# Moving two casts and a table load within the in-order queues of a fused NNMF and transformer kernel

## What was changed

In `factorise`, ScalarE's cast of the ratio's high part moves ahead of the deviation's three functions within each step. VectorE's product of the first half of h moves, in the steps below the eighth, ahead of the normalisation. In `layers`, the load of the logarithm's and exponential's tables moves ahead of the output's cast.

```diff
             def step(st):
+                if (task := st.task(LAG_CONV)) is not None:
+                    n, turn, q = task
+                    act.wait_ge(ratio_halo[n % 2], 32 * (IMAGES // 2 * turn + n // 2) + 32)
+                    for k in range(2):
+                        if st.task(LAG_CONV + 1) is not None:
+                            act.wait_ge(S["update_ready"], 2 * st.task(LAG_CONV + 1)[2] + k + 1)
+                        act.activation(inner_half(ratio_hi, k), rows_of(half(ratio[:, n % 2], k)), ACT.Copy)\
+                            .then_inc(S["ratio_hi_ready"], 1)
                 if (n := st.first(AHEAD_STD)) is not None:
 ...
-                if (task := st.task(LAG_CONV)) is not None:
-                    (the same cast of ratio_hi)
 ...
+            def first_half_updated(st):
+                if (task := st.task(LAG_CONV)) is not None:
+                    n, _, q = task
+                    dve.wait_ge(S["update_ready"], 2 * q + 1)
+                    dve.tensor_tensor(half(h[0:CORE, n], 0), bank_half(UPDATE, 0), half(h[0:CORE, n], 0), ALU.mult)\
+                        .then_inc(S["first_u_ready"], 1)
+
             def step(st):
+                early = st.turns is None and st.s < IMAGES
 ...
+                if early:
+                    first_half_updated(st)
                 if (task := st.task(LAG_SUM)) is not None:
 ...
-                if (task := st.task(LAG_CONV)) is not None:
-                    (the same product)
+                if not early:
+                    first_half_updated(st)
 ...
                     for step in range(TAIL):
-                        round_out(step)
                         stds = any(chunk(step, stage) is not None for stage in (B_VAR, A_VAR, A_VAR2))
                         if stds and not log_exp_tables:
                             act.preload_act_table_set("natural_log_exp_and_others")
                             log_exp_tables = True
+                        round_out(step)
                         f_std(step)
```

## The computation

```python
def body(i, h):                                   # 25 times, for 8 images
    recon = conv_transpose2d(h, w, padding, groups)
    ratio = x / (recon + EPS)
    h = h * conv2d(ratio, w, padding, groups)
    h = h / (h.sum(axis=1, keepdims=True) + EPS)
    return h
...
x_norm = layernorm_cf(x, ln1_w, ln1_b)
x = x + nnmf_conv2d(jax.nn.relu(x_norm), w_nnmf)
...                                               # then, on tokens t of x:
h = jax.nn.gelu(h @ w1 + b1, approximate=False) @ w2 + b2
...
t = t + _L1_attn_ref(_ln_t(t), ...)               # linear attention, no softmax
t = t + _L1_ffn_ref(_ln_t(t), ...)                # quantised feed-forward
```

## Baseline

| what | value |
|---|---|
| median of 3 runs | 3296.51 us (3293.04 to 3298.33) |
| the profiled execution's own time | 3300.32 us |
| its span | 3298.6 us |
| TensorE (PE) busy | 3163.6 us, 96% |
| VectorE (DVE) busy | 2784.5 us, 84% |
| ScalarE (ACT) busy | 2176.9 us, 66% |
| GpSimd (POOL) busy | 1772.6 us, 54% |
| PE busy in 100 to 150 us | 43.08 of 50 us, granted clock 0.80 |
| PE busy in 400 to 600 us | 200.00 of 200 us, granted clock 1.00 |
| PE busy in 3000 to 3298 us | 258.57 of 298 us, granted clock 0.95 |

### Its profile

How to read it: one execution, slowest core, us unless ns; L and a number is a source line. 1 busy time by engine, 2 the same in 40 slices (tenths; PEclk the granted TensorE clock), 3 DMA queues, 4 the chain that set the end, 5 groups by cost and what they waited for, 6 DMA issues and landing times. The chain is left out here.

```text
span 3298.6 us, 48414 instructions
## 1 busy us (share of the span) xinstructions
PE 3163.6 (96%) x16286; PEld 2624.4 (80%) x16286; DVE 2784.5 (84%) x3432; ACT 2176.9 (66%) x3018; POOL 1772.6 (54%) x1194
## 2 busy tenths in 40 slices
PE   6899999999999999999999999999999999599987
PEld 3578888888888888888888888888888888365553
DVE  4689999989999999999998999999999999457776
ACT  3556666666666666666666666666666666499985
POOL 4465555555555555555555555555555555344431
PEclk8899999999999999999999999999999999699998
DMA  5011111111111111111111111111111112321101
GB/s 124 13 18 20 20 19 19 20 19 19 19 19 19 19 19 19 19 20 19 20 20 19 19 19 19 19 19 19 19 20 19 19 20 52 64 45 23 23 15 30
DMA packets 99122, 80.80 MB, mean 24 GB/s; under 512 B 43702, under 2 KB 98302, under 8 KB 99070
## 3 DMA queue, kind: packets, MB, share of 16 engines
q1 hardware_dynamic: 90814, 79.77, 15.4%
q10 hardware_dynamic: 8256, 0.38, 0.2%
HBM read 19.85 MB, written 14.49 MB: 10 GB/s over the span
## 5 line engine op out<-in xcount | busy, mean ns | idle before, releaser
L312 POOL TENSOR_TENSOR ratio_lo<-ratio,ratio_hi 120x784 fp32r<-120x784 f32 x400 | 691.0, 1747 | 703.8 <-ACT ratio_hi L505 703.8
L327 POOL TENSOR_TENSOR h_lo<-h,h_hi 120x784 fp32r<-120x784 f32 x384 | 658.3, 1734 | 447.2 <-ACT h_hi L546 447.2
L108 PE MATMUL banks<-ratio_hi,taps_hi 120*96 120x392 f32 x2400 | 837.0, 349 | 24.0 <-DVE group_sum L622 11.4
L108 PE MATMUL banks<-ratio_lo,taps_hi 120*96 120x392 f32 x2400 | 834.7, 348 | 0.0
L108 PE MATMUL banks<-ratio_hi,taps_lo 120*96 120x392 f32 x2400 | 833.0, 347 | 0.0
L108 PE MATMUL banks<-h_hi,taps_hi 120*96 120x392 f32 x2316 | 801.3, 346 | 0.0
L108 PE MATMUL banks<-h_lo,taps_hi 120*96 120x392 f32 x2316 | 800.7, 346 | 0.0
L108 PE MATMUL banks<-h_hi,taps_lo 120*96 120x392 f32 x2316 | 797.2, 344 | 0.0
L505 ACT ACTIVATE ratio_hi<-ratio 120x784 fp32r<-120x784 f32 x400 | 322.2, 853 | 712.0 <-DMA ratio<-ratio 707.7
L591 DVE SCALAR_TENSOR_TENSOR banks<-banks,rinv 96x784 f32<-96x784 f32 x384 | 375.8, 979 | 160.4 <-ACT rinv L486 160.4
L108 PEld LDWEIGHTS banks<-ratio_hi,taps_hi 120*96 120x96 f32 x2400 | 389.4, 162 | 78.9 <-issue 28.4
(11 more groups left out here) (186 smaller groups left out, 3738.1 us busy)
## 6 DMA issues: line engine op xcount, KB each, us to landing
ratio<-ratio SPq DMA_DIRECT2D x400, 63.0 KB
h<-h SPq DMA_DIRECT2D x384, 63.0 KB
xn<-x_scratch SPq DMA_DIRECT2D x32, 147.0 KB
h_scratch<-h SPq DMA_DIRECT2D x64, 73.5 KB
h_in<-h_scratch SPq DMA_DIRECT2D x16, 294.0 KB, 5.4
out<-result SPq DMA_DIRECT2D x16, 294.0 KB, 3.9
x_in<-in_x SPq DMA_DIRECT2D x16, 168.0 KB, 5.1
x_scratch<-in_x SPq DMA_DIRECT2D x8, 294.0 KB, 6.1
```

What stands on the lines that cost most here:

```text
L108: last = pe.matmul(out, T[taps][:, kind, t, :], v[:, g * BLOCKS:(g + 1) * BLOCKS, at:at + SIDE], start=(n == 0), stop=(n == 3 * TAPS - 1))
L312: pool.tensor_tensor(inner_half(ratio_lo, k), rows_of(half(ratio[:, n % 2], k)), inner_half(ratio_hi, k).bitcast(F32), ALU.subtract).then_ ...
L327: pool.tensor_tensor(inner_half(h_lo, k), rows_of(half(h[:, n], k)), inner_half(h_hi, k).bitcast(F32), ALU.subtract).then_inc(S["h_lo_read ...
```

## Measured

The kernel needs nearly the same time, 0.26% less.

The changed kernel took 3285.52 us (median of 7 runs, 3283.91 to 3288.29), the kernel before 3293.86 us beside it (7 runs, 3291.2 to 3298.33). The ratio is 0.9974, with a 95% interval of 0.9964 to 0.9984: 8.3 us or 0.26% faster.

What follows compares the result with a forecast made beforehand. The prediction took TensorE's waits and low clock to bound the first steps, and the chain behind the output's cast the layers. Its terms, -20 + 9 = -11 us, gave 3286.0 us, 8 times in 10 between 3274.0 and 3295.0.

Steps and rivals of the forecast that it cites:

- Both signs: Opposite effects expected: the first steps gain some 20 us, the layers lose 9 us.
- the clock's term: First steps: without idle, the 0.80 granted clock improves, about 2 us more per step, 8 to 10 us, less sure.
- Those 2.69 us go: First steps: with the cast first, TensorE's idle ahead of the convolution goes in about five steps, 13 us.
- VectorE's earlier first product: Last two or three of the first steps: it takes about 1 us out of VectorE's tail.
- So the delay stays: Layers: the moved table load holds the output's cast back 0.71 us each time; 10 us lost, 9 counted.

## Review

### Why the prediction was right, and where its sizes were off

The forecast was 11 us less by a gain of some 20 us in the first steps and a loss of 9 us in the layers, 3286 us in all; the kernel took 3285.5 us, 8.3 us less than the kernel before beside it, which itself ran at 3293.9 instead of the earlier 3296.5 us. Both signs were right and both sizes too large: the first part gave 16.2 us, the layers took 4.4. The two errors, 3.8 and 4.6 us, nearly cancel, and the closeness of the sum is chance. The forecast's own terms for the first part (13 us of waits, 8 to 10 of clock, 2 to 3 of VectorE's product) add up to 23 to 26 us; it counted some 20 of them and called the clock's term less sure.

**The main cause: the early cast takes a wait out of TensorE's queue, and with it the low clock that had often followed.** With the changes of the first part alone the kernel was 16.2 us faster (ratio 0.9951, 0.9935 to 0.9966); with the table load alone it was 4.4 us slower (1.0013, 1.0004 to 1.0022). Of the first part's gain the cast alone brought 10.3 us by the runs' times (0.9966, 0.9953 to 0.9979) and 13.5 us by the trace.

**"Those 2.69 us go, in about five steps: 13 us."** Right in kind, too large: the wait of 2.69 us stood in three steps of the trace between 98 and 157 us. Those three steps fell from 58.9 to 43.3 us, 15.6 us less; 7.2 us of that is idle time (8.1 before, 0.9 after). In the steps behind them waits for VectorE's sum of the groups took its place: all waits of TensorE from 82 us to the second iteration fell from 19.3 to 9.0 us, with cast and product together: 10.3 us instead of 13.

**"Without idle I expect about 2 us more per step" from the clock.** Right: the rest of those 15.6 us, 8.4 us or 2.8 per step, is matmuls at full clock. It was tested by filling the idle time with matmuls nobody needs: 7.0 us faster (0.9977, 0.9968 to 0.9987), and the convolution's first matmuls started 0.18 us apart instead of 0.33. The page "TensorE: Matmul & The Clock Gate" of the Trainium skill (Part 1: The HAM clock gate) says that the clock is low by default and that activity releases it; this run agrees.

But 2.8 us per step is the upper end. In the four traces whose first part waits 2.69 us three times (the kernel before, and the kernels with VectorE's product alone, with the table load alone and with only a square of ScalarE's moved in the layers) the convolution's first half behind the wait took 3.7 to 6.4 us, which is 0 to 2.7 us more than at full clock and 1.7 us on average. With the table load alone, for instance, the third such step went on at full clock:

```profile
137.57 0.39 PE L108 MATMUL banks<-ratio_hi,taps_hi 120*96 120x392 f32 x1 [2.69 <-issue]
137.80 0.35 PE L108 MATMUL banks<-ratio_hi,taps_lo 120*96 120x392 f32 x1
137.99 0.34 PE L108 MATMUL banks<-ratio_lo,taps_hi 120*96 120x392 f32 x1
```

So the forecast's 2 us per step were a fair mean, and the kernel before, with 2.7 us in each of three steps, is the worst of the four traces.

**"VectorE's earlier first product takes about 1 us out of its tail in the last two or three of these steps."** Too small: alone it brought 2.9 us (0.9989, 0.998 to 0.9998), by the trace 4.1 us, and two steps fell from 12.7 and 13.4 us to 11.1 and 11.0. The forecast counted the product's own 0.96 us. What it left out is that these steps are a loop of waits (the convolution's end, VectorE's sum of the groups, ScalarE, TensorE and back), in which low clock and waits come back with the delay; that this is the source of the whole 4 us was only read, not tested apart.

**"So the delay stays: 10 us lost, of which I count 9."** This is the step that was mis-sized: the layers lost 4.4 us by the runs, 4.8 by the two traces. The delay itself is as forecast: the output's cast starts 0.74 us later against its sums (forecast 0.71), and TensorE and VectorE wait for it. But an ordinary step grew only from 12.69 to 12.86 us. VectorE's stretch from the output's cast to the next hidden layer was taken as fixed, and it shrank: its cast to 8 bits fell from a median of 1.61 us to 0.77, while its relu rose from 0.78 to 1.03 us, 0.59 us less for both; 0.74 less 0.59 is 0.15, and the step grew by 0.17. Here is the cast in the trace before, by source line from 2992 to 3170 us (duration in ns: least, median, most):

```profile
L1363 DVE CAST act<-z x14: 1428/1613/1626, 3000.4 to 3167.1; 128x1176 fp8e5<-128x1176 f16 x14
```

and after:

```profile
L1370 DVE CAST act<-z x14: 772/773/1402, 2997.4 to 3164.8; 128x1176 fp8e5<-128x1176 f16 x14
```

Before, GpSimd's product with the MLP's deviation (1.02 us) started 0.04 us ahead of the cast and the cast ended 0.63 us behind it; now ScalarE's deviation comes earlier against VectorE, and the product is over by then. The page "SBUF — State Buffer" of the Trainium skill (SBUF: two separate sides) calls the port that the two share an exclusive lock, held for a whole instruction; the cast's times fit that: 0.98 us of waiting and 0.63 of work in the one case, 0.77 in the other. VectorE's shorter stretch could count because ScalarE's own way to gelu shrank too: with one table load moved ahead of the cast, from the cast's start to the end of gelu's load it took 9.07 us instead of 10.17 (before, without idle time), and then waited 0.55 us for the hidden layer's sums. That VectorE's shorter stretch is why the loss is half the forecast is numbers that add up, not an isolated test: moving GpSimd's product ahead of the cast in the old order only pushed it under the relu (0.78 to 1.56 us), and the time stayed (1.0001, 0.9992 to 1.001); in that run gelu started 0.02 us behind its own table load, which a faster cast would not have moved.

**What stays open.** The first part's 16.2 us and the layers' -4.4 us make 11.8 us, the whole change measured 8.3 us with an interval of about 5 to 12 us. The parts' own intervals (11 to 21 us faster, 1 to 7 us slower) allow it. Part of it may be the early steps' own spread: with the first part in its old order, the stretch from the last images' loads to the first logarithm took 126.6 us in the kernel before and 121.9 and 121.8 us in two other traces, where the loads landed sooner and the clock was low for less time behind the waits; with both changes it took 108.8 and 108.1 us. By traces with a like start the first part thus gives 17.8 or 13.8 us, on either side of the runs' 16.2. The layers spread too: 450.1 to 453.2 us in six traces with the table load in its old place, against 457.5 and 457.7 us with it moved.

### What to carry to other kernels

A wait in front of a run of matmuls costs its length and often the low clock of the matmuls behind it as well; here the second was between nothing and as much again, so one trace does not give its price. Before an instruction is put into an engine's idle time, look at who waits for the instruction that it pushes back: in the kernel before, ScalarE was busy for 137 of 150 us in the layers, and still the load moved into its gap cost 4.4 us, since the cast behind it starts the other engines' chain. And a chain of VectorE's work is not of fixed length when another engine shifts against it.

### What the runs showed of the hardware

- TensorE's low level (1.2 GHz) followed idle time, but not each time: in the kernel before a stretch of 13 us with 2.6 us of idle time ran at a granted clock of 1.00, and with the product alone the first step with 2.69 us of idle time had 0.92 where before it had 0.83; with the table load alone the third such step had 1.00. Extra matmuls in the gap kept the level at 2.4 GHz in all three steps (1.00).
- VectorE's relu and cast on 16-bit and 8-bit data took twice as long under GpSimd's product (cast 0.77 to 1.61 us, relu 0.78 to 1.56 us). Of the relu's three instructions only the one that ran into the product was held up, from 0.32 to 1.10 us.
- A table load took 1.28 us, and the function behind it started 0.01 us after it: load and all, the switch took 1.30 us (3028.03 to 3029.33).
